# Value products with V stationary, later residuals, and feed-forward statistics of ten groups moved into the feed-forward stage

## The diff under test

Value products. Before, the probabilities of a head (keys x 64 queries) are loaded as weights and V streams, 54 columns wide, so that the queries are on the output's partitions. After, V (18 columns) is loaded and the probabilities stream (64 columns); the output of four heads lies in four strips of 32 partitions with the queries along the free dimension. ScalarE copies a unit's result to memory, TensorE turns it back by four transposes, and VectorE normalises a whole unit in one go, about one unit later. The residuals follow it.

Feed-forward scalars. Statistics and factors of groups 0 to 5 are made in the last three steps of the attention stage, and those of groups 6 to 15 in the steps of the feed-forward stage. Of the RMS factor, GpSimd keeps the square root; the sum, the reciprocal and the product go to VectorE. Groups 0 to 3 are normalised before the feed-forward stage begins, as before, but groups 2 and 3 earlier in GpSimd's order.

Start. The gates load on ScalarE's queue, the zeros of one key tile are made by ScalarE instead of GpSimd, and some of VectorE's setup is in another order.

```diff
-            def weighted_values(g, parity, unit, pair):
-                e = g * 2 * UP + unit * UP + pair
-                pe.wait_ge(s_prob, e * 2 + 2)
-                need(pe, s_attn, e - 1)
-                for n in range(HP):
-                    for b in range(2):
-                        at = (unit * UB + pair * 2 + b) * HP * 2 * VC + n * 2 * VC
-                        last = pe.matmul(ps_o[64 * b:64 * b + 64, 512 * pair + 64 * n:512 * pair + 64 * n + VW],
-                                         prob[:, pair * 2 + b, n, :], v_b[parity][:, at:at + VW], start=True, stop=True)
+            def weighted_values(g, parity, unit, batches):
+                u = g * 2 + unit
+                pe.wait_ge(s_prob, u * UB + batches[-1] + 1)
+                if 0 in batches:
+                    need(pe, s_oT, u)
+                for b in batches:
+                    for n in range(HP):
+                        at, row, col = ((unit * UB + b) * HP + n) * 2 * VC, VP * (n % 4), TOK // 2 * (b // 2) + P * (n // 4) + S * (b % 2)
+                        last = pe.matmul(ps_o[row:row + 2 * VC, col:col + S], v_b[parity][:, at:at + 2 * VC], prob[:, b, n, :],
+                                         start=True, stop=True)
...
+            def values_back(u):
+                pe.wait_ge(s_oT, u + 1)
+                need(pe, s_attn, u)
+                for t in range(UP):
+                    for half in range(2):
+                        last = pe.transpose(ps_o[:, TOK + 2 * P * t + P * half:TOK + 2 * P * t + P * half + P],
+                                            oT_sb[:, 2 * P * t + P * half:2 * P * t + P * half + P], ident[:, :])
+                last.then_inc(s_o_ps, 1)
...
+            def copy_values(u):
+                act.wait_ge(s_pv_ps, u * UP + UP)
+                need(act, s_o_ps, u)
+                act.copy(oT_sb[:, :], ps_o[:, 0:TOK]).then_inc(s_oT, 1)
...
                 for b in range(UB):
+                    if b == 2 and not (isinstance(u, int) and u == 0):
+                        copy_values(u - 1)
...
# TensorE, step(g)
                 key_scores(g, parity, 1, 0)
                 key_scores(g, parity, 1, 1)
                 if known(g, 1, GROUPS):
-                    weighted_values(g - 1, 1 - parity, 1, 1)
+                    weighted_values(g - 1, 1 - parity, 1, (2, 3))
...
-                weighted_values(g, parity, 0, 0)
+                if known(g, 1, GROUPS):
+                    values_back(g * 2 - 1)
+                weighted_values(g, parity, 0, (0,))
                 transpose_maxima(g * 2 + 1)
+                weighted_values(g, parity, 0, (1,))
...
# VectorE, step(g)
                 if after:
                     spread_v(g, parity, 1)
+                    normalise(u - 2, 0)
                 if ahead:
                     stats(g + 3, 1 - parity)
                     dve.wait_ge(s_bn, g + 4)
-                maxima(u + 1, (0, 1))
-                if after:
-                    normalise(u - 1, 1, 1)
-                maxima(u + 1, (2, 3))
+                maxima(u + 1, (0, 1, 2, 3))
                 split_maxima(u + 1)
...
                 if more:
                     spread_v(g + 1, 1 - parity, 0)
                 if after:
-                    ffn_stats(g - 1)
-                    dve.wait_ge(f_bn, g)
+                    normalise(u - 1, 1)
...
-                if after:
-                    ffn_variance(g - 1, 1 - parity)
...
+                if isinstance(g, int) and g >= GROUPS - 3:
+                    for parity_of, of in enumerate((2 * (g - GROUPS + 3), 2 * (g - GROUPS + 3) + 1)):
+                        ffn_stats(of)
+                        dve.wait_ge(f_bn, of + 1)
+                        ffn_variance(of, parity_of)
...
# VectorE, ffn_step(i)
                 if exists(i - 2):
                     mean_square(i - 2)
+                if exists(i + 6):
+                    ffn_stats(i + 6)
+                    dve.wait_ge(f_bn, i + 7)
...
                 if exists(i - 2):
+                    scale(i - 2, parity)
                     finish(i - 2, parity)
                 if exists(i + 2):
                     ffn_lo(i + 2, parity)
+                if exists(i + 6):
+                    ffn_variance(i + 6, parity)
...
+            def scale(g, parity):
+                dve.wait_ge(f_rt, g + 1)
+                dve.tensor_tensor(rt_eps[:, :], rt[:, :], rms_eps[:, :], ALU.add).then_inc(f_eps, 1)
+                dve.wait_ge(f_eps, g + 1)
+                dve.reciprocal(rt_inv[:, :], rt_eps[:, :]).then_inc(f_recip, 1)
+                dve.wait_ge(f_recip, g + 1)
+                dve.tensor_tensor(rs[parity][:, :], rt_inv[:, :], tanh_g[:, 1:2].to_broadcast([P, GP]), ALU.mult).then_inc(f_rs, 1)
...
# GpSimd, step(g): the last three steps
+                if isinstance(g, int) and g == GROUPS - 1:
+                    ffn_scalars(3, 1)
+                    ffn_norm(3, 1)
+                if known(g, 1, GROUPS):
+                    residual(g * 2 - 1, 1)
+                if isinstance(g, int) and g == GROUPS - 3:
+                    ffn_scalars(0, 0)
+                    ffn_scalars(1, 1)
+                if isinstance(g, int) and g == GROUPS - 2:
+                    ffn_scalars(2, 0)
                     ffn_norm(2, 0)
-                    ffn_norm(3, 1)
...
# GpSimd, ffn_step(i)
                 if exists(i - 2):
-                    ffn_scale(i - 2, parity)
+                    ffn_root(i - 2)
                 if exists(i + 4):
                     ffn_norm(i + 4, parity)
+                if exists(i + 5):
+                    ffn_scalars(i + 5, 1 - parity)
```

More of the change, by code:

```diff
@@ L55, in program @@
     VC = D + 1
-    VW = 3 * 2 * VC
+    VP = 32
     BG = 2 * GP
@@ L139, in program @@
         km = [sb(f"km{i}", [P, UB, UP, HQ, 64], F32R) for i in range(2)]
-        v_b = [sb(f"v_b{i}", [P, BG * HP * 2 * VC + VW]) for i in range(2)]
+        v_b = [sb(f"v_b{i}", [P, BG * HP * 2 * VC]) for i in range(2)]
         exp_sb = [sb(f"exp_sb{i}", [P, BG, 2]) for i in range(2)]
@@ L256, in spread @@
                 sp.wait_ge(s_k32, g + 1)
-                for b in (range(2, UB) if isinstance(g, int) and g == 0 else range(UB)):
+                for b in (range(3, UB) if isinstance(g, int) and g == 0 else range(UB)):
                     rows = slice(32 * b, 32 * b + 32)
@@ L486, in ffn_hi @@
                 act.copy(xh[parity][:, :], ps_m[:, 0:TOK]).then_inc(f_xh, 1)
+            act.wait_ge(s_const, CONSTANTS)
+            act.activation(km[0][:, :, :, :, :].rearrange("p b u a s -> p (b u a s)"),
+                           ones[:, 0:1].to_broadcast([P, UB * UP * HQ * S]), ACT.Copy, scale=0.0).then_inc(s_zero[0], 1)
             act.wait_ge(d_gate, 32)
@@ L494, in _ @@
             act.wait_ge(s_zero[0], 2)
-            for b in range(2):
+            for b in range(3):
                 rows = slice(32 * b, 32 * b + 32)
@@ L595, in _ @@
                               kept_inv[:, :].unsqueeze(2).to_broadcast([PAIRS, 2, S]), ALU.mult).then_inc(s_mask, 1)
[L597 to L600, removed]
             dve.wait_ge(s_maskT_ps, 1)
@@ L615, in _ @@
             last.then_inc(s_mix, 1)
+            dve.wait_ge(s_wT_ps, 1)
+            for i in range(2):
+                dve.tensor_copy((wqT, wkT)[i][:, :].rearrange("p (a d j) -> p a j d", a=HQ, j=HJ),
+                                ps_s[:, P * i:P * i + P].rearrange("p (a j d) -> p a j d", a=HQ, j=HJ)).then_inc(s_wT, 1)
             stats(1, 1)
@@ L677, in take_maxima, with normalise @@
                 dve.tensor_copy(nmaxT[buf][:, :], ps_s[:, 512:512 + 2 * P]).then_inc(s_nmaxT, 1)
[L679 to L684, removed]
+            def normalise(u, buf):
+                dve.wait_ge(s_o_ps, u + 1)
+                got = ps_o[:, TOK:2 * TOK].rearrange("p (t n w) -> p t n w", t=UP, n=HP)[:, :, :, 0:2 * VC].rearrange("p t n (c e) -> p t n c e", c=2)
+                dve.reciprocal(rden[buf][:, :, :, :], got[:, :, :, :, D]).then_inc(s_rden, 1)
+                dve.wait_ge(s_rden, u + 1)
                 need(dve, s_x1, u - 1)
-                dve.tensor_tensor(attn[buf][:, pair].rearrange("p c n d -> p n c d"), got[:, :, :, 0:D],
-                                  rden[buf][:, pair, :, :].unsqueeze(3).to_broadcast([P, HP, 2, D]), ALU.mult).then_inc(s_attn, 1)
+                for t in range(UP):
+                    last = dve.tensor_tensor(attn[buf][:, t].rearrange("p c n d -> p n c d"), got[:, t, :, :, 0:D],
+                                             rden[buf][:, t, :, :].unsqueeze(3).to_broadcast([P, HP, 2, D]), ALU.mult)
+                last.then_inc(s_attn, 1)
             def ffn_stats(g):
@@ L740, in _ @@
             weight_sums()
-            maxima(0, (0, 1))
             stats(2, 0)
             dve.wait_ge(s_bn, 3)
-            maxima(0, (2, 3))
+            masked_means(2, 0)
+            aggregate(0)
+            maxima(0, (0, 1, 2, 3))
             dve.wait_ge(s_hl0, 1)
@@ L775, in step @@
                 take_maxima(u + 1, 1)
```

(88 more changed lines are left out.)

44 lines of the change are left out of this document (18 added, 26 removed).

## What the kernel has to compute

```python
x = x + tanh(g_xattn) * xattn(layernorm(x), ctx, ctx, mask, Wq, bq, Wk, bk, Wv, bv)
x = x + tanh(g_ffn)   * ffn(layernorm(x), w_up, w_down)

# xattn: 16 heads of 8 features
score = einsum('bhqd,bhkd->bhqk', q, k) + where(mask == 0, -1e10, 0)
out   = einsum('bhqk,bhkd->bhqd', softmax(score), v)

# ffn: d_ff = 512, both linears ternary
def ternary_linear(x, w):
    alpha = mean(abs(w)); w_t = sign(w) * (abs(w) > 0.5 * alpha)
    rms = sqrt(sum(x * x, -1)) / sqrt(d)
    return einsum('bsd,fd->bsf', x / (rms + 1e-8), w_t)
out = ternary_linear(gelu(ternary_linear(x, w_up)), w_down)
```

## The kernel as it stood

| | before |
|---|---|
| median of 3 runs | 405.9 us (405.68 to 408.66) |
| profiled execution, its own time | 405.69 us |
| its span | 403.9 us |
| mean granted TensorE clock | 0.958 |
| TensorE, VectorE, ScalarE, GpSimd busy | 91%, 71%, 54%, 63% |
| granted clock, 100 to 140 us (attention) | 1.00 |
| granted clock, 260 to 280 us (seam between the stages) | 0.70 |
| granted clock, 280 to 320 us (feed-forward begins) | 0.89 |
| granted clock, 320 to 360 us (feed-forward) | 1.00 |
| first 20 us: TensorE busy | 10.59 us |
| value products (L931): instructions, busy time | 2048, 73.8 us |

### Profiler output for the unedited kernel

How to read it: one execution, slowest core, us unless ns; L and a number is a source line. 1 busy time by engine, 2 the same in 40 slices (tenths; PEclk the granted TensorE clock), 3 DMA queues, 4 the chain that set the end, 5 groups by cost and what they waited for, 6 DMA issues and landing times. The chain is left out here.

```text
span 403.9 us, 16818 instructions
## 1 busy us (share of the span) xinstructions
PE 366.2 (91%) x6616; PEld 314.0 (78%) x6616; DVE 288.2 (71%) x876; ACT 217.0 (54%) x357; POOL 254.6 (63%) x353
## 2 busy tenths in 40 slices
PE   1866999999999999999999999478699999999996
PEld 1755888888888888888888888356489898989886
DVE  8956798897897898898898887625255656465553
ACT  1424665565566566566557557213665757575750
POOL 7627365865855855855856824340879878786554
PEclk9969999999999999999999999958789999999996
DMA  5633333232332332342242012000000101010112
GB/s 151 151 91 76 81 86 80 71 95 60 82 92 52 84 97 52 80 102 52 78 104 53 17 43 56 2 2 2 2 1 28 54 26 52 26 52 28 52 32 73
DMA packets 56501, 24.40 MB, mean 60 GB/s; under 512 B 28752, under 2 KB 54288, under 8 KB 56464
## 3 DMA queue, kind: packets, MB, share of 16 engines
q1 hardware_dynamic: 55408, 23.48, 23.0%
q10 hardware_dynamic: 1056, 0.39, 0.4%
HBM read 11.27 MB, written 4.19 MB: 38 GB/s over the span
## 5 line engine op out<-in xcount | busy, mean ns | idle before, releaser
L476 ACT ACTIVATE prob<-ps_q,exp_sb 128x512 f32<-128x512 f32 x128 | 92.5, 773 | 94.2 <-PE ps_q L919 84.8
L662 DVE TENSOR_REDUCE nmax<-ps_s 128x8 f32<-128x512 f32 x128 | 82.3, 685 | 10.7 <-PE ps_s L893 7.7
L931 PE MATMUL ps_o<-v_b,prob 128*64 128x54 f32 x2048 | 73.8, 226 | 0.6 <-ACT prob L476 0.6
L931 PEld LDWEIGHTS ps_o<-v_b,prob 128*64 128x64 f32 x2048 | 65.6, 139 | 10.5 <-issue 3.3
L348 POOL TENSOR_TENSOR X<-X,attn 128x256 f32 (+1 forms) x32 | 23.4, 732 | 64.5 <-DVE attn L686 64.2
L1071 PE MATMUL ps_o<-wdT,h 128*128 128x128 f32 x496 | 61.1, 282 | 1.0 <-DVE ctx_in L829 0.9
L1071 PEld LDWEIGHTS ps_o<-wdT,h 128*128 128x128 f32 x496 | 58.2, 196 | 1.6 <-issue 1.0
L893 PE MATMUL ps_s<-km,qm 128*128 128x256 f32 x256 | 51.7, 321 | 5.0 <-issue 3.2
L893 PEld LDWEIGHTS ps_s<-km,qm 128*128 128x128 f32 x256 | 36.5, 192 | 19.3 <-DVE v_b L653 7.9
L914 PE MATMUL ps_q<-qm,km 32*64 32x256 f32 x1024 | 44.2, 402 | 5.3 <-DVE xl L733 1.6
L829 DVE SCALAR_TENSOR_TENSOR ctx_in<-ps_o,rs,X 128x128 f32<-128x128 f32 x62 | 17.5, 344 | 32.5 <-POOL rs L424 32.5
(11 more groups left out here) (132 smaller groups left out, 712.0 us busy)
## 6 DMA issues: line engine op xcount, KB each, us to landing
X<-in_x SPq DMA_DIRECT2D x16, 256.0 KB, 2.8
ctx_in<-in_ctx SPq DMA_DIRECT2D x16, 256.0 KB, 3.2
qm<-q SPq DMA_DIRECT2D x64, 64.0 KB, 2.0
km<-k SPq DMA_DIRECT2D x62, 64.0 KB, 2.0
out<-ctx_in SPq DMA_DIRECT2D x15, 256.0 KB, 2.3
mask_rep<-in_mask_BxS_ik SPq DMA_DIRECT2D x32, 64.0 KB, 3.0
wu_in<-in_L_ffn_w_up SPq DMA_DIRECT2D x1, 256.0 KB, 5.3
wd_in<-in_L_ffn_w_down SPq DMA_DIRECT2D x1, 256.0 KB, 6.2
```

The source lines that it names most:

```text
L476: act.activation(prob[:, b].rearrange("p n s -> p (n s)"), ps_q[:, 512 * b:512 * b + 512], ACT.Exp, scale=cols[:, 0:1], bias=cols[:, 1:2]) ...
L662: dve.tensor_reduce(nmax[:, :, :, a], ps_s[:, 512 * (a % 2):512 * (a % 2) + 512].rearrange("p (h b s) -> p h b s", h=2, b=UB), AX.X, ALU.m ...
L931: last = pe.matmul(ps_o[64 * b:64 * b + 64, 512 * pair + 64 * n:512 * pair + 64 * n + VW], prob[:, pair * 2 + b, n, :], v_b[parity][:, at: ...
```

## Expected

TensorE was taken to bound the attention stage. From 405.9 us, attention gives 11, the seam 9 and the start 1, and the feed-forward stage costs 9: 394 us, range 382 to 403.

## On the chip

Slower: a run takes 6.7% more time than it did.

The changed kernel takes 434.1 us (median of 4 runs, 431.1 to 438.2) against 405.8 us for the kernel before (4 runs, 403.4 to 408.7): the ratio is 1.0675, 95% interval 1.0572 to 1.0777. It is slower by 28 us. The profiled execution took 436.72 us with a span of 434.8 us; its mean granted clock was 0.941 (before: 0.958).

A forecast was written before the change was run, and what follows sets the result against it.

The forecast's parts named there:

- the worst case: Whole kernel: loads no faster, transposes and later maxima cost 0.5 us a unit, feed-forward loses 9 us, seam returns 9: 422 us.
- the cost of this stage: Feed-forward stage: GpSimd at 7.4 us and more a step is slower than TensorE; 1.1 us over eight steps, 9 us lost.
- 11 us saved: Attention stage: net 0.6 us a unit, 19 us over 32 units, of which 11 us was kept as the gain.
- The mechanism on TensorE: Attention: half a unit's value products take some 0.6 us instead of 1.14; transposes add about 0.45 us not overlapped.
- a wait I had named and priced too low: Attention: TensorE already waits 0.30 us for row maxima, and normalising both pairs now precedes the first maximum of every other unit.
- The seam: Between the stages: earlier normalised input for groups 2 and 3 returns most of 6.7 us idle and some low clock: 9 us.
- The start: Start of the kernel: the change there gives 1 us.
- My way to slower: Whole kernel: the new loads get no faster than 1.14 us and feed-forward loses 9 us; slower by over 1% had chance 0.11.
- Its milder case: Whole kernel: the way to slower with only half of the unit cost, called more likely, at 411 us.
- the unit cost: Attention: the transposes and the later maxima cost 0.5 us a unit if the new loads do not get faster.

## Review

### Why the prediction was wrong

I forecast 394 us (382 to 403) with a chance of 0.78 for faster and 0.11 for slower; it is 434.1 us against 405.8 us for the kernel before, above the range and also above the 422 us that I gave as the worst case.

The main cause is the feed-forward stage. The moved statistics tie the in-order queues of VectorE and GpSimd to one another. In the changed kernel twelve steps of that stage took 110.5 us instead of 79.9. The kernel before with only the feed-forward part of the change took 436.0 us, 110.8 of them in these steps; the changed kernel without the moved statistics and factors took 407.2 us. With all the moved work in place, a second tile for the variances brought it to 419.8 us, and the square root put ahead of the factors in GpSimd's order to 406.5 us. So most of the loss is not the work but two waits in line: VectorE's write of the next variances waited up to 4.3 us for GpSimd to release the single tile (27.2 us in all), with the mean square, the squares' sum and the output behind it; and behind that, GpSimd's root stood after five operations for a group needed later.

The step of mine that failed is the cost of this stage. I took GpSimd's work per step (7.4 us against 6.4 us for TensorE's) as the price, as if the only question were how fast each engine works when nothing holds it, and got 9 us; it lost 30.6 us. The work itself was sized well: in the kernel with both edits GpSimd's step is 7.5 us and the stage loses 6.5 us. That this lies so near my 9 us is partly luck. TensorE's step was 6.65 us and not 6.4, since 40 us held 6.0 groups and not 6.2, and 3.2 of the 6.5 us fall in a single step of 9.9 us. But I did not follow who waits for whom in the order written. The code showed both: one variance tile with a wait for the group before, at the end of VectorE's step, and the root at the head of GpSimd's step, behind the factors that end the step before. Each closes a ring: VectorE waits for GpSimd's last operation of a step, GpSimd's next for VectorE's first of the next one, and GpSimd's normalisation in turn for TensorE's transposition, which stands behind a matmul that waits for VectorE.

I had also left out what idle time costs on TensorE. In the twelve steps it lost 18.4 us idle, and 12.2 us more since matmuls after a gap ran at a lower granted clock: 0.55 on average in the 6.5 us after a stretch of 3.5 us with 0.63 us of work. Before, the stage had no gap and a clock of 1.00. With two variance tiles, a wait of 2.7 us for the output was followed by 32 matmuls in 5.44 us instead of 3.83 us, which is 1.6 us more.

Attention: I forecast 11 us saved; it lost 9.4 us (1.6 of them in one long group of the profiled execution). The mechanism on TensorE was right, its size was not. Half a unit's value products fell by 0.4 us (1.08 us from start to start to about 0.68), where I took 0.54; turning the results back takes 0.55 us a unit, where I took 0.45. That is 0.25 us saved a unit instead of 0.6, 8 us in all. The other half is a wait I had named and priced too low: I kept 8 of 19 us back for it, and the 8 us saved together with the 9.4 us lost make it some 17 us, an estimate. With the division of a whole unit ahead of the row maxima in every other unit, TensorE waited 0.99 us for a maximum once a group, and over two groups it was idle for 2.7 us where it had been idle for 0.4. With that division put behind the second maximum the group fell from 16.03 to 15.16 us and the kernel from 434.1 to 424.3 us. Even so attention gained only 1.7 us over the kernel before, as TensorE was still idle for 1.0 us in two groups. Making VectorE and GpSimd lighter in attention gave nothing at all: in the kernel before with only the feed-forward part of the change attention took 198.6 us against 198.7. In the kernel before TensorE had been busy for 30.28 of 30.71 us there, so it bounds the stage.

The seam, where I expected the earlier normalised input of groups 2 and 3 to fill TensorE's idle time: I forecast 9 us back and it gave 3.4. With two variance tiles it gave 10 us (45.8 against 55.8). So the same wait of VectorE for the variance tile, which already acts in the last attention steps, took two thirds of it back. That the 10 us come from the early normalisation is likely but not shown, since no run changed that alone. The start, where I forecast 1 us, gave 3.2 us in the profiled execution (1.4 to 3.8 in the other kernels that have it), and the end 2.4 us, which I had not counted; but the kernel without the moved statistics, which has both, is not faster than the one before, so together they are no more than what attention loses.

My way to slower did not hold either. It rested on value products that get no faster, and they did, and it took the feed-forward loss as 9 us. Its milder case was also added up wrongly: 422 us less half of the unit cost, 8 us, is 414 us and not 411.

### What to carry to other kernels

Before moving work to an engine that has room, follow in the written order what stands behind it: an in-order engine that waits for another one's last operation delays everything after it, so give a small tile that goes back and forth two copies, and place what another engine waits for ahead of what is needed later (here these two edits were worth 28 us without removing an instruction). Price a wait in a dense TensorE stretch above its length, since the matmuls that follow may run at the lower clock. A faster product in a pipelined stage saves only what the next wait allows, so look first at what the engine waits for right behind it.

### What the runs showed of the hardware

GpSimd's power of a 128x4 tile takes 1.01 or 1.9 to 2.0 us, and it depends on VectorE. In the kernel before, fourteen of sixteen started inside VectorE's addition of two 128x1024 tiles, and these are the long ones:

```profile
334.94 1.22 DVE L813 TENSOR_TENSOR sq_pair<-prob 128x1024 f32<-128x1024 f32 x1
335.07 1.95 POOL L417 TENSOR_TENSOR rt<-mean_sq,half_exp 128x4 f32<-128x4 f32 x1 [0.17 <-DVE mean_sq L807]
...
336.20 0.69 DVE L815 TENSOR_TENSOR sq_sum<-sq_pair 128x512 f32<-128x512 f32 x1
```

In the changed kernel eleven of sixteen took 1.01 us (one of them at 347.47 above, ahead of that addition), against one of sixteen before, so the mean fell from 1857 to 1304 ns with the same instruction. There the lengthening fell on its neighbour, and on VectorE as well: the second addition took 1.41 us instead of 0.69, and GpSimd's subtraction beside it

```profile
348.44 2.00 POOL L385 TENSOR_TENSOR ln_c<-X,f_mean 128x512 f32 x1
```

took 2.00 instead of 1.04 us. One power does not fit: with the square root ahead of the factors, one that started together with the addition took 1.01 us. The Trainium skill says in GPSIMD Engine Reference, Specifications, that GpSimd's memory interfaces are shared with VectorE and contend with VectorE's instructions that have two inputs from that memory; all but that one case agree, though no run here took the addition away to show it.

With V loaded (18 columns) and four strips of output, 32 value matmuls take 0.64 us from the start of the first to the end of the last (at 158.68 above), 20 ns each with the drain of the last one counted in. The Trainium skill says in TensorE: Matmul & The Clock Gate, Wait — 56ns, not 53.3ns?, that start-to-start never drops below about 25 ns; with the output in four column strips this trace shows less, and the measurement decides. Whether loads, streams or issue set the 20 ns was not tried.
